# Expert tiles in line, the gain copy behind the low half of hT, and scatters that may overlap within an expert

**Profiler page.** How to read it: one execution, slowest core, us unless ns; L and a number is a source line. 1 busy time by engine, 2 the same in 40 slices (tenths; PEclk the granted TensorE clock), 3 DMA queues, 4 the chain that set the end, 5 groups by cost and what they waited for, 6 DMA issues and landing times. The chain is left out here.

```text
span 2297.9 us, 34557 instructions
## 1 busy us (share of the span) xinstructions
PE 2107.9 (92%) x10638; PEld 1768.8 (77%) x10639; DVE 1446.7 (63%) x2121; ACT 1098.8 (48%) x1992; POOL 798.9 (35%) x621
## 2 busy tenths in 40 slices
PE   6999999989999999899999998999999985568884
PEld 5888888867888888678888887888888864556663
DVE  3667666775777776666666767776666664752221
ACT  3555555554555555554555555555555543423331
POOL 1333333323333333233333333333333322335552
PEclk9999999999999999999999999999999995569998
DMA  3444444545444445443444444454444444625555
GB/s 121 108 112 114 110 110 116 143 121 148 106 114 110 110 110 147 110 129 98 115 118 116 116 116 133 116 137 111 113 116 116 116 96 158 197 66 91 91 90 127
DMA packets 174971, 269.38 MB, mean 117 GB/s; under 512 B 24984, under 2 KB 106904, under 8 KB 174816
## 3 DMA queue, kind: packets, MB, share of 16 engines
q1 hardware_dynamic: 162880, 239.24, 41.2%
q0 software_dynamic: 9888, 24.81, 5.6%
q10 hardware_dynamic: 2112, 4.19, 0.6%
HBM read 115.26 MB, written 22.87 MB: 60 GB/s over the span
## 5 line engine op out<-in xcount | busy, mean ns | idle before, releaser
L354 POOL TENSOR_TENSOR pT_lo<-moved,pT_hi 128x512 fp32r<-128x512 f32 x256 | 330.4, 1301 | 714.5 <-ACT pT_hi L386 658.7
L415 ACT ACTIVATE probs<-ps_scores,neg_max 128x1024 f32<-128x1024 f32 x256 | 285.6, 1116 | 160.6 <-DVE neg_max L491 135.2
L491 DVE TENSOR_REDUCE neg_max<-ps_scores 128x1 f32<-128x1024 f32 x256 | 313.1, 1224 | 38.9 <-PE ps_scores L23 28.4
L498 DVE STREAM_TRANSPOSE blocks<-probs 128x1024 f32<-128x1024 f32 x256 | 316.0, 1235 | 0.0
L386 ACT ACTIVATE pT_hi<-moved 128x512 fp32r<-128x512 f32 x512 | 281.9, 625 | 46.8 <-DMA moved<-blocks 42.7
L21 PE MATMUL ps_proj<-wvp_hi,ctxT_hi 128*128 128x256 f32 x1024 | 291.0, 284 | 4.8 <-DVE kT_lo L469 2.6
L23 PE MATMUL ps_proj<-wvp_hi,ctxT_lo 128*128 128x256 f32 x1024 | 290.9, 284 | 0.0
L22 PE MATMUL ps_proj<-wvp_lo,ctxT_hi 128*128 128x256 f32 x1024 | 290.7, 284 | 0.0
L386 ACT ACTIVATE kT_hi<-ps_proj 128x512 fp32r<-128x512 f32 x128 | 76.5, 598 | 310.2 <-PE ps_proj L23 310.2
L469 DVE TENSOR_TENSOR v_lo<-ps_proj,v_hi 128x256 fp32r<-128x256 f32 x256 | 106.0, 414 | 179.1 <-ACT v_hi L386 178.9
L21 PE MATMUL ps_scores<-kT_hi,qT_hi 128*128 128x512 f32 x512 | 203.1, 397 | 16.7 <-issue 11.4
(11 more groups left out here) (182 smaller groups left out, 4300.7 us busy)
## 6 DMA issues: line engine op xcount, KB each, us to landing
moved<-blocks SPq DMA_DIRECT2D x1024, 128.0 KB, 2.4
wqk_raw<-in_L_xattn_Wq_dram SPq DMA_DIRECT2D x64, 256.0 KB, 2.9
wqk_raw<-in_L_xattn_Wk_dram SPq DMA_DIRECT2D x64, 256.0 KB, 3.2
wv_raw<-in_L_xattn_Wv_dram SPq DMA_DIRECT2D x32, 512.0 KB, 4.7
wo_raw<-in_L_xattn_Wo_dram SPq DMA_DIRECT2D x64, 256.0 KB, 2.6
w_raw<-_ffn_expert_gate_up_dram SPq DMA_DIRECT2D x32, 256.0 KB, 3.4
ctx_raw<-in_ctx_dram SPq DMA_DIRECT2D x4, 1024.0 KB, 5.5
xn<-in_x_dram SPq DMA_DIRECT2D x4, 1024.0 KB, 7.9
```

The source lines that it names most:

```text
L354: nc.gpsimd.tensor_tensor(out, whole, high.bitcast(F32), ALU.subtract).then_inc(ready, 1)
L415: nc.scalar.activation(probs[:, i % 2], ps_scores[i % 2][:], ACT.Exp, bias=neg_max[:, ring, i:i + 1], accum_out=row_sum[:, ring, i:i + 1]) ...
L491: nc.vector.tensor_reduce(neg_max[:, ring, i:i + 1], ps_scores[i % 2][:], AX_X, ALU.max, negate=True).then_inc(max_ready, 1)
L498: nc.vector.transpose(blocks[:, :, i].rearrange("p c k j -> p k c j"), probs[:, i % 2].rearrange("p (k c j) -> p k c j", c=NB, j=BLK)).the ...
```

**Starting point.**

| what | before |
|---|---|
| time, median of 3 runs (lowest, highest) | 2293.58 us (2292.56, 2299.01) |
| the profiled execution: its time, its span | 2299.63 us, 2297.9 us |
| 2120 to 2180 us (expert tiles): TensorE, GpSimd, ScalarE, VectorE busy | 52.66, 30.89, 18.78, 17.57 us of 60 |
| the same stretch: granted TensorE clock, DMA share | 1.00, 0.51 |
| 2258 to 2298 us (last tiles, output): TensorE, GpSimd busy | 12.62, 7.04 us of 40 |
| first scatter, last scatter start | 2057.2 us, 2277.4 us |

**Task.**

```python
    topk_scores, topk_idx = jax.lax.top_k(probs, TOP_K)            # TOP_K = 2
    topk_scores = topk_scores / jnp.sum(topk_scores, axis=-1, keepdims=True)
    ...
    for e in range(NUM_EXPERTS):
        inter = inter + jnp.where(m, x, 0) @ expert_gate_up[e]     # 512 -> 2 * 256
    gate = inter[..., 0::2]
    up = inter[..., 1::2]
    h = (up + UP_SCALE) * jax.nn.silu(gate * GATE_SCALE)
    for e in range(NUM_EXPERTS):
        out_rows = out_rows + jnp.where(m, h, 0) @ expert_down[e]  # 256 -> 512
    out = jnp.zeros_like(hs).at[token_slots].add(out_rows * scores_sorted[:, None])
    ...
    x = x + jnp.tanh(g_ffn[0]) * _L0_ffn_ref(_layernorm(x, axis=-1), ...)
```

**Patch.** All 39 tiles of `expert_tiles` are written out one by one, with constant column numbers, so the copies of a tile's column of token and row numbers go, and the indirect transfers read `slot_token` and `slot_sum` directly. VectorE subtracts for the low half of `hT` first, and only then loads the expert number and copies the gain. A scatter waits for its predecessor only where `tile_edge` says that the expert changed; else it waits only for the scatter three tiles back. Spare rows are doubled, alternating by tile. The routing has three more short VectorE steps.

```diff
+            nc.gpsimd.iota(pad_int[:], pattern=[[P, 2]], base=T + 1, channel_multiplier=1).then_inc(filled, 1)
...
-            step(nc.vector.tensor_scalar(slot_pad[:], slot[:], 0.0, pad[:], ALU.is_equal, ALU.mult))
+            for c in range(2):
+                step(nc.vector.tensor_scalar(slot_pad[:, c::2], slot[:, c::2], 0.0, pad[:, c:c + 1], ALU.is_equal, ALU.mult))
...
+            step(nc.vector.tensor_tensor(edge[:, 1:TILES], expert[:, 1:TILES], expert[:, 0:TILES - 1], ALU.not_equal))
+            step(nc.vector.tensor_scalar(tile_edge[:, 1:TILES], edge[:, 1:TILES], 16.0, None, ALU.mult))
...
-            for j in range(3):
+            for j in range(TILES):
                 step(j, j % 2)
-            with eng.Fori(0, (TILES - 5) // 2) as i:
-                for parity in (1, 0):
-                    step(2 * i + 4 - parity, parity)
-            for j in range(TILES - 2, TILES):
-                step(j, j % 2)
...
-            def add(j, parity):
-
-                pool.wait_ge(y_ready, j + 1)
-                pool.wait_ge(sum_rows_ready, j + 1)
-                if inside(j, 1, TILES):
-
-                    pool.wait_ge(y_added[1 - parity], 16 * ((j + 1) // 2))
-                take_sum_rows(j + 1 if inside(j, 0, TILES - 1) else 0, 1 - parity)
...
+            def gather(j, parity):
+                if j >= 2:
                     pool.wait_ge(hT_done, j - 1)
                     pool.wait_ge(gain_ready, j - 1)
+                nc.gpsimd.indirect_dma_start(h[:, parity], None, h_rows,
+                                             bass.IndirectOffsetOnAxis(ap=slot_token[:, j:j + 1], axis=0)
+                                             ).then_inc(gathered[parity], 16)
+
+            def add(j, parity):
+
+                if j >= 3:
+
+                    new_expert = pool.value_load(tile_edge[0:1, j:j + 1], min_val=0, max_val=16)
+                    pool.wait_ge(y_added[1 - parity], new_expert + 16 * ((j - 1) // 2))
+                    pool.sem_inc(former_added, 1)
+                elif j:
+                    pool.wait_ge(y_added[1 - parity], 16)
+                pool.wait_ge(y_ready, j + 1)
+                nc.gpsimd.indirect_dma_start(sums, bass.IndirectOffsetOnAxis(ap=slot_sum[:, j:j + 1], axis=0),
+                                             y[:, parity], None, compute_op=ALU.add).then_inc(y_added[parity], 16)
...
             def hT_of(j, parity):
-                e = dve.value_load(tile_expert[0:1, bass.ds(j, 1)], min_val=0, max_val=E - 1)
+                dve.wait_ge(hT_high, j + 1)
+                nc.vector.tensor_tensor(hT[1][:], ps_hT[parity][:], hT[0][:].bitcast(F32), ALU.subtract).then_inc(hT_low, 1)
+                e = dve.value_load(tile_expert[0:1, j:j + 1], min_val=0, max_val=E - 1)
                 dve.wait_ge(gathered[parity], 16 * (j // 2 + 1))
-                if inside(j, 2, TILES):
+                if j >= 2:
 
                     dve.wait_ge(act_ready, j - 1)
                 nc.vector.tensor_copy(gain[:, parity:parity + 1], h[:, parity, bass.ds(D + e, 1)]).then_inc(gain_ready, 1)
-                dve.wait_ge(hT_high, j + 1)
-                nc.vector.tensor_tensor(hT[1][:], ps_hT[parity][:], hT[0][:].bitcast(F32), ALU.subtract).then_inc(hT_low, 1)
```

More of the change, by code:

```diff
@@ L678, in experts @@
         tile_expert = sb("tile_expert", [1, TILES], I32)
+        tile_edge = sb("tile_edge", [1, TILES], I32)
         with ExitStack() as weight_stack:
@@ L682, in experts @@
             route(nc, x2, g_ffn, router, gate_up, down, h_rows,
-                  ident, slot_token, slot_sum, tile_expert, weights)
-            expert_tiles(nc, h_rows, sums, out, ident, slot_token, slot_sum, tile_expert, weights)
+                  ident, slot_token, slot_sum, tile_expert, tile_edge, weights)
+            expert_tiles(nc, h_rows, sums, out, ident, slot_token, slot_sum, tile_expert, tile_edge, weights)
 def route(nc, x2, g_ffn, router, gate_up, down, h_rows,
-          ident, slot_token, slot_sum, tile_expert, weights):
+          ident, slot_token, slot_sum, tile_expert, tile_edge, weights):
     B, S, D = x2.shape
@@ L732, in route @@
         token_int = sb("token_int", [P, TT], I32)
[L733 to L737, removed]
+        pad_int = sb("pad_int", [P, 2], I32)
+        columns = sb("columns", [P, 5])
+        gate, tanh_gate, eps = (columns[:, i:i + 1] for i in range(3))
+        pad = columns[:, 3:5]
         raw = sb("w_raw", [P, PIECE_RING, D])
@@ L780, in route @@
         expert = sb("expert", [1, TILES])
+        edge = sb("edge", [1, TILES])
         ps_hT = [bank(f"ps_hT{i}", [P, D]) for i in range(2)]
@@ L875, in _ @@
             nc.gpsimd.iota(token_int[:], pattern=[[P, TT]], base=1, channel_multiplier=1).then_inc(filled, 1)
-            nc.gpsimd.iota(pad_int[:], pattern=[[0, 1]], base=T + 1, channel_multiplier=1).then_inc(filled, 1)
+            nc.gpsimd.iota(pad_int[:], pattern=[[P, 2]], base=T + 1, channel_multiplier=1).then_inc(filled, 1)
             pool.wait_ge(filled, 7)
@@ L1097, in _, with expert_tiles @@
                           stop=i == CHOICES * TT - 1).then_inc(marks_used, 1)
-def expert_tiles(nc, h_rows, sums, out, ident, slot_token, slot_sum, tile_expert, weights):
-    T, D = sums.shape[0] - P, sums.shape[1]
+def expert_tiles(nc, h_rows, sums, out, ident, slot_token, slot_sum, tile_expert, tile_edge, weights):
+    T, D = sums.shape[0] - 2 * P, sums.shape[1]
     E, KW = weights[0].shape[1:3]
@@ L1127, in sem @@
             return stack.enter_context(nc.semaphore(name))
-        tokens = sb("e_tokens", [P, 2], I32)
-        sum_rows = sb("e_sum_rows", [P, 2], I32)
         h = sb("e_h", [P, 2, D + E])
@@ L1144, in expert_tiles @@
         gathered = [sem(f"e_gathered{i}") for i in range(2)]
-        tokens_ready = sem("e_tokens_ready")
         hT_done = sem("e_hT_done")
@@ L1157, in expert_tiles @@
         gain_ready = sem("e_gain_ready")
-        sum_rows_ready = sem("e_sum_rows_ready")
         y_added = [sem(f"e_y_added{i}") for i in range(2)]
+        former_added = sem("e_former_added")
         out_stored = sem("e_out_stored")
         def over_tiles(eng, step):
-            for j in range(3):
-                step(j, j % 2)
-            with eng.Fori(0, (TILES - 5) // 2) as i:
-                for parity in (1, 0):
-                    step(2 * i + 4 - parity, parity)
-            for j in range(TILES - 2, TILES):
+            for j in range(TILES):
                 step(j, j % 2)
         def inside(j, low, high):
-            return not isinstance(j, int) or low <= j < high
+            return low <= j < high
         block = stack.enter_context(nc.Block())
@@ L1179, in _ @@
         def _(pool):
-            def take_tokens(j, parity):
-                if inside(j, 1, TILES):
-                    pool.wait_ge(tokens_ready, j)
-                if inside(j, 2, TILES):
-                    pool.wait_ge(gathered[parity], 16 * (j // 2))
-                nc.gpsimd.tensor_copy(tokens[:, parity:parity + 1], slot_token[:, bass.ds(j, 1)]).then_inc(tokens_ready, 1)
-            def gather(j, parity):
-                nc.gpsimd.indirect_dma_start(h[:, parity], None, h_rows,
-                                             bass.IndirectOffsetOnAxis(ap=tokens[:, parity:parity + 1], axis=0)
-                                             ).then_inc(gathered[parity], 16)
@@ L1195, in take_sum_rows @@
-            def take_sum_rows(j, parity):
-                nc.gpsimd.tensor_copy(sum_rows[:, parity:parity + 1], slot_sum[:, bass.ds(j, 1)]).then_inc(sum_rows_ready, 1)
-            def add(j, parity):
-                pool.wait_ge(y_ready, j + 1)
-                pool.wait_ge(sum_rows_ready, j + 1)
-                if inside(j, 1, TILES):
-                    pool.wait_ge(y_added[1 - parity], 16 * ((j + 1) // 2))
-                take_sum_rows(j + 1 if inside(j, 0, TILES - 1) else 0, 1 - parity)
-                nc.gpsimd.indirect_dma_start(sums, bass.IndirectOffsetOnAxis(ap=sum_rows[:, parity:parity + 1], axis=0),
-                                             y[:, parity], None, compute_op=ALU.add).then_inc(y_added[parity], 16)
@@ L1225, in _ @@
-            over_tiles(pool, step)
+                nc.gpsimd.indirect_dma_start(h[:, parity], None, h_rows,
[11 more added lines that the diff above has]
+                                             y[:, parity], None, compute_op=ALU.add).then_inc(y_added[parity], 16)
@@ L1226, in _ @@
+            for j in range(TILES):
+                gather(j, j % 2)
+                if j >= 3:
+                    add(j - 3, (j - 3) % 2)
             for j in range(TILES - 3, TILES):
@@ L1314, in expert_of @@
             def expert_of(j):
-                return pe.value_load(tile_expert[0:1, bass.ds(j, 1)], min_val=0, max_val=E - 1)
+                return pe.value_load(tile_expert[0:1, j:j + 1], min_val=0, max_val=E - 1)
             def actT_of(j, parity):
@@ L1356, in flamingo_block @@
     B, S, D = x.shape
```

(2 more changed lines are left out.)

**Predicted.** The prediction took VectorE's chain and the scatter chain, sharing 5.77 us, to bound each tile. From 2293.6 us it took 20 for tiles and 2.5 for the drain, added 0.6 for routing: 2271.7, rounded to 2272; range 2264 to 2284.

**After the run.** Run time went down by 0.96%.

The changed kernel takes 2273.22 us (median of 4 runs, 2272.35 to 2274.79); the kernel before took 2295.27 us beside it. The ratio is 0.9904, 95% interval 0.9886 to 0.9921, so it is faster by 22.05 us.

What follows compares the result with a forecast made beforehand.

Steps and rivals of the forecast that it cites:

- The sum: Whole kernel: 2293.6 - 20 - 2.5 + 0.6 = 2271.7, rounded to 2272 us.
- an unnamed 0.1 us in each tile: Expert tiles: 5.2 us a tile was allowed, over a TensorE floor of 5.05 to 5.1 us.
- Two chains share the period: Expert tiles: VectorE's chain and the scatter chain share 5.77 us; loosening either alone would give little back.
- the next floor: Expert tiles: TensorE's own work takes 5.05 to 5.1 us; at 5.2 us a tile, 35 tiles save 20 us.
- If the overlap fails: Expert tiles: scatters still run at landing plus issue, 5.4 us a tile, and the time is near 2281 us.
- The drain: After the last tile: neighbouring scatters overlap, which saves 2 to 3 us more.
- Expert changes: Scatters, seven times at most: waits of under half a microsecond fit into the second y buffer.
- More routing steps: Routing ahead of the tiles: three more short VectorE steps cost about 0.6 us.
- Strongest way to the other side: Expert tiles: register load, wait and scatters slowing each other add 0.25 us or more each, near 2302 us; slower 0.03.

**Why the prediction was right, and where it was not.**

The forecast was 2272 us, 2264 to 2284; measured were 2273.22. The sum came out, with two steps wrong: what serial scatters would take, which the sum did not use, and the price of a change of expert, which an unnamed 0.1 us in each tile covered. The main cause of the 22 us is that two chains of nearly equal length, each longer than TensorE's own work in a tile, were shortened together: VectorE's (activation product, load of the expert number, gain copy, low half) by the new order, and the scatters' (landing, column copy, issue) by writing the tiles in line. With these two parts and every scatter still waiting for its predecessor, by a constant, the path from the first silu to the first store fell from 233.57 to 210.83 us, which is 22.7 of the 25.1 us that the whole change takes off it. (The medians differ by 22.05 us and not by 25.1, as the trace of before is of a slow execution, 2299.63 us.)

- **Two chains share the period, neither alone gives much.** Shown for VectorE's, not for the scatters'. The low half first, alone in the loop, gave 3 us (2292.20 against 2295.16): the wait for it was gone, and the wait for a landing stayed, 62.1 us in 180. The tiles in line alone gave 8 us (2287.03), and in line with the overlap, the gain copy still first, gave 17 of the 22 us (2277.97). But neither leaves VectorE's chain as it was: the gap ahead of the gain copy fell from 0.82 us to 0.58 and 0.44. That gap is mostly VectorE's load of the expert number into a register, which takes 0.30 us by itself and up to 1.0 us while GpSimd issues a gather of rows. Of 37 loads, 34 were held up like this before, 27 and 9 in these two kernels. So earlier scatters, and with them earlier gathers, shorten VectorE's chain too. The two chains are coupled, which the forecast did not see.
- **TensorE's work is the next floor, 5.05 to 5.1 us; 5.2 us a tile, 20 us in all.** The floor is right within 0.1 us: quiet tiles take 5.00 us. The mean interval from one tile's silu to the next is 5.217 us, and 38 intervals give 21.5 us. TensorE waited 5.3 us of 180, where before it waited 22.1 us for the low half alone. That 5.2 came out is partly luck: it was the floor and 0.1 us for nothing named. Of the measured 0.22 us above 5.00, most comes from the changes of expert (below), which the forecast had at nothing.
- **If the overlap fails, scatters run at landing plus issue, 5.4 us a tile.** This is the step that was wrong. It took the landing of 4.9 us and about 0.5 to 0.6 us of issue. With every scatter behind its predecessor by a constant wait, the hand-over from a landing to the next scatter is 0.4 us on the mean and 0.27 at the least. There the scatter's own instruction carries the wait for the landing; before, a column copy stood between the two, and the hand-over was 0.86 us or more in nearly all tiles. Serial scatters then take 5.22 us, and the tile took 5.214, the same as with the overlap. With the low half first, the overlap brings nothing to the mean tile.
- **The drain gives 2 to 3 us.** It gave 3.6. In line and the new order gave 1.1 of it (13.83 to 12.69 us from the last silu to the store), the overlap 2.5 (to 10.22). Letting only the last three scatters overlap gave the same path as the whole change, 208.59 against 208.45 us. That kernel's median, 2275.95 us, is 21.1 us below the kernel before measured beside it, the change's is 22.05 below, and the intervals of the two ratios overlap.
- **Expert changes, with waits of under half a microsecond, fit into the second y buffer.** Wrong. At the seven changes the scatter leaves 1.3 to 2.1 us after the copy of y began, the others from the fourth on 0.87 to 1.06, so it is 0.45 to 1.2 us late. At five of these places TensorE shows long intervals two and three tiles on, such as 5.41 and 5.89 us; those ten intervals hold 6.4 of the 8.2 us by which all 38 exceed 5.00. The trace of after at one of them (timeline, and TensorE's load of the expert number, with its shortest, median and longest time in ns):

```profile
2133.93 1.59 POOL L1194 DMA_INDIRECT sums<-e_y,slot_sum  x1 [2.73 <-DMA sums<-e_y,slot_sum]
2135.82 0.98 POOL L1180 DMA_INDIRECT e_h<-h_rows,slot_token  x1 [0.30 <-issue]
...
2140.39 0.99 POOL L1180 DMA_INDIRECT e_h<-h_rows,slot_token  x1 [0.30 <-issue]
...
2141.03 0.66 PE L1286 MATMUL ps_e_hT<-m_ident,e_h 128*128 128x128 f32 x4 [0.28 <-DMA e_h<-h_rows,slot_token]
...
L1290 PEldq TENSOR_LOAD <-tile_expert x1: 753/753/753, 2141.0 to 2141.0; - x1
...
2142.36 0.49 PE L21 MATMUL ps_e_y<-weights_hi,e_actT_hi 128*128 x1 [0.67 <-issue]
```

  The scatter leaves late, the gather behind it on GpSimd too, and the transposes wait 0.28 us for its rows. The 0.67 us that follow are TensorE's own load of the expert number: it started at 2141.04, while the next gather, shifted too, was being issued, and took 0.75 us instead of 0.30, to 0.42 us after the gather's end. At the same five places TensorE stands idle 0.51 to 0.70 us before a down product, and each of these ends 0.97 to 1.00 us after the end of a gather; shorter ones before gate-up products (0.23 to 0.53 us) end 0.54 to 0.87 us after one. Together with the 0.28 they hold 4.7 of the 6.4 us. So the delay goes not through the y buffer but through the gathers to the register loads. The overlap wins quiet tiles of 5.00 us and pays them back at the edges; with serial scatters by constants more of TensorE's 74 loads are held up (33, against 16), but no idle time after one is over 0.34 us, and the mean interval is the same.
- **More routing steps cost 0.6 us.** Right. The first gather starts 4.71 us after the copy of the slots in every kernel with the new steps, and 4.14 us in the two without: 0.57 us. The whole way from the routing's start to the first silu, 126.88 against 126.81 us, does not show it, as that way varies more than that: from 126.6 to 128.9 us among the kernels with the new steps.
- **Strongest way to the other side: register load, wait and two scatters in flight stretch a tile.** It did not come true, but half of the hazard is real. With the same load and wait at every tile, so that every scatter is serial, the kernel took 2295.81 us: the whole gain was gone, and scatters were 5.73 us apart against 5.22 with a constant wait. From a landing to the scatter passed 0.83 us or more, against 0.27 at the least. The load itself (0.29 us) was done before the landing. What the traces point to is the place of the wait: it stands ahead of the scatter as an instruction of its own, and the scatter follows such a wait after 0.80 us with a constant too. The change pays it at the seven changes of expert (0.82 to 1.10 us there) and nowhere else, as the other scatters wait for `y`, and that wait the scatter carries itself: it leaves 0.28 us after the copy. Two scatters in flight did not slow each other: the ten that start before the former has landed take 4.8 us at the median, like all.

GpSimd's busy time says nothing of the scatter chain: a scatter is booked for 1.59 us and lands after 4.8. The Trainium skill, page "Perfetto Trace Analysis", section "DMA Instruction — SWDGE (GPSIMD)", says that the profiled end of such an instruction is when the last descriptor has been written, not when the data has moved. This trace agrees, with 3.2 us between the two. The Trainium skill, page "DMA: Bandwidth & Descriptors", section "Anatomy of one DMA — SWDGE (gpsimd) path", fits 2.0 us plus bytes over 436e3, which for the 256 KB of a scatter is an estimate of 2.6 us. Here the accumulating indirect scatter takes 4.8 us from issue to landing, and the measurement decides.

**What to carry to other kernels.**

Where two chains of waits are within a tenth of each other, a change to one alone shows little, and the trace of that half-change names the other; test them together before dropping either. Check too whether they are coupled: here a late scatter made a late gather, and the gather held up register loads on two other engines. Before overlapping transfers, measure what their serial chain costs once the small copies and waits in the hand-over are gone: here it already kept pace, and the overlap was worth 2.4 us at the drain. Where a transfer waits for two things, look which wait it carries itself: the other one costs about 0.5 us more when it ends last, and in these kernels the wait on a value in a register always stood ahead of the transfer.

**What the runs showed of the hardware that was not expected.**

- A scatter on GpSimd starts 0.27 us after the end of the wait that its own instruction carries, and 0.80 us (constant) or 0.83 us (register value) after the end of a wait that stands ahead of it. With the landing moved from the first kind to the second, serial scatters went from 5.22 to 5.73 us apart and the kernel from 2279.02 to 2295.81 us (two sets of runs; from the first silu to the first store it is 18.4 us). That the kind of wait, and not the increment between wait and scatter, makes the difference rests on the 0.80 us, where there is no increment.
- A load of one value into a register of TensorE or VectorE takes 0.30 us, also while GpSimd issues a scatter (17 loads of TensorE in the changed kernel, none over 0.31). One that runs into a gather's instruction on GpSimd takes up to 1.0 us and mostly ends 0.41 us after that instruction (0.28 in the loop). What in the gather holds the load no run tells.
- This load made the gap of VectorE ahead of the gain copy: 0.82 us in the loop, 0.58 in line with serial scatters, 0.44 in line with overlapping ones, as 34, 27 and 9 of 37 loads were held up.
- Two accumulating scatters in flight did not slow each other visibly. In the changed kernel ten scatters start before the former has landed, by 0.1 to 1.5 us; their median landing is 4.8 us, as for all, and 4.9 before.
